# First score group of an attention and expert kernel from float32 projections

## The edit

The first group takes real heads 0, 2, 4 and 6, whose rows stand at partitions 0, 32, 64 and 96 of the float32 projection; each score is a float32 product of 16 rows, and two heads are made as a pair. ScalarE writes the first k and q projections as float32, q in two halves. The selecting matrices and their products go, and so does the early split on VectorE; GpSimd makes these parts now, for the stores alone. Heads are dealt to groups in even and odd order. VectorE builds the first mask tiles, in steps -11 to -9 and 2. The second q projection is emptied at step 4 rather than at step 1. One product with the identity is added in each of steps 4 to 8. The ring of score tiles has 15 places, where it had 13.

```diff
@@ -31,29 +31,23 @@
...
 Q_PART = [0, 0, 0, 1, 1, 2]
-K_PART = [0, 1, 2, 0, 1, 0]
 PAIR_RUNS = [(0, 3), (3, 5), (5, 6)]
...
 QK_RING = 3
-SP_RING = 13
+SP_RING = 15
 PT_SETS = 5
...
-WARM = {"start": 15}
-
-
-BY_TENSOR = 2
-
-
-START = [(-15, "xT", 0, "act", 4), (-15, "xT", 1, "act", 5), (-13, "k", 0, "act", 3), (-11, "q", 0, "act", 6),
-         (-10, "sk", 0, "act", 3), (-9, "sk", 1, "act", 4), (-8, "q", 1, "dve", 0), (-7, "sq", 0, "act", 5),
-         (-6, "sq", 1, "act", 6)]
-START_LATER = [(4, "k", 1, "dve"), (6, "v", 0, "dve"), (8, "v", 1, "dve"), (11, "v", 2, "dve"), (14, "v", 3, "dve")]
+WARM = {"first group": 1, "start": 15}
+
+
+START = [(-15, "xT", 0, "act", 4), (-15, "xT", 1, "act", 5), (-13, "k", 0, "act", 3), (-11, "q", 0, "act", 6)]
+START_LATER = [(1, "q", 1, "dve"), (3, "k", 1, "dve"), (5, "v", 0, "dve"), (7, "v", 1, "dve"), (9, "v", 2, "dve"), (11, "v", 3, "dve")]
 PROJECTIONS = [6, 8, 12, 15, 39, 42, 55, 57, 60, 63]
...
@@ -207,8 +201,9 @@
...
         am = [am0, sb("am1", [P, QT, S], F32, att)]
-        qs = [sb(f"qs{i}", [96, 4, S], BF16, att) for i in range(QK_RING)]
-        ks = [sb(f"ks{i}", [96, 4, S], BF16, att) for i in range(QK_RING)]
+        qs = [sb(f"qs{i}", [P if i == 0 else 96, 4, S], BF16, att) for i in range(QK_RING)]
+        ks = [sb(f"ks{i}", [P if i == 0 else 96, 4, S], BF16, att) for i in range(QK_RING)]
+        first_qk = [t[0][:, 0:2, :].rearrange("p a s -> p (a s)").bitcast(F32) for t in (qs, ks)]
         va = [va0, sb("va1", [P, QT, H, 32], F32, att)]
...
@@ -404,7 +399,6 @@
...
         s_am0 = sem("first_am_by_vector")
-        s_sel = sem("selectors_ready")
         s_bqk = sem("qk_bias_in")
...
@@ -421,8 +415,7 @@
...
         s_bqs = sem("scaled_query_bias")
-        s_high0 = sem("first_high_parts_ready")
-        s_parts0 = sem("first_low_parts_ready")
+        s_q0 = sem("first_queries_ready")
         s_parts = sem("parts_ready")
...
@@ -492,7 +485,23 @@
...
-            eng.wait_ge(*((s_parts0, 4 - 2 * n) if n < 2 else (s_parts, n - 1)))
+            eng.wait_ge(s_parts, (2, 1)[n] if n < 2 else n + 1)
+
+        def head(g, j):
+
+            return 8 * (g // 2) + g % 2 + 2 * j
+
+        def unit(h, qt):
+
+            return 8 * (h // 2) + 2 * qt + h % 2 if h < 4 else 4 * h + qt
+
+        def head_of(u):
+
+            return 2 * (u // 8) + u % 2 if u < 16 else u // 4
+
+        def tile_of(u):
+
+            return u % 8 // 2 if u < 16 else u % 4
...
@@ -502,9 +511,6 @@
...
-        selectors = [t[:, :].bitcast(BF16)[:, 0:3 * BY_TENSOR * 6 * DH].rearrange("p (k h c d) -> p k h c d", k=3, h=BY_TENSOR, d=DH)
-                     for t in (sp[SP_RING - 4], sp[SP_RING - 3])]
-
         def bank(j):
...
@@ -531,7 +537,8 @@
...
                 if b:
-                    sp.wait_ge(s_am, QT * b + qt - 3)
+                    n = QT * b + qt - 2
+                    sp.wait_ge(*((s_am0, n - 1) if n < 4 else (s_am, n - 3)))
                 to, signal, _ = mask_place(b, qt)
...
@@ -550,11 +557,11 @@
...
                     sp.wait_ge(s_score, 16 * (G - QK_RING + 1))
-                lo_h = 0 if G else BY_TENSOR
-                sp.dma_start(qs[G % QK_RING][:, lo_h:4, :], q_d[b, 4 * g + lo_h:4 * g + 4].rearrange("h k d t -> (k d) h t")).then_inc(s_qkin[G % QK_RING], 16)
+                heads = slice(head(g, 0), head(g, 3) + 1, 2)
+                sp.dma_start(qs[G % QK_RING][0:96, :, :], q_d[b, heads].rearrange("h k d t -> (k d) h t")).then_inc(s_qkin[G % QK_RING], 16)
                 for lo, hi in PAIR_RUNS:
-                    src = k_d[b, 4 * g + lo_h:4 * g + 4, 0:hi - lo].rearrange("h k d t -> (k d) h t")
-                    sp.dma_start(ks[G % QK_RING][DH * lo:DH * hi, lo_h:4, :], src).then_inc(s_qkin[G % QK_RING], 16)
+                    src = k_d[b, heads, 0:hi - lo].rearrange("h k d t -> (k d) h t")
+                    sp.dma_start(ks[G % QK_RING][DH * lo:DH * hi, :, :], src).then_inc(s_qkin[G % QK_RING], 16)
...
@@ -582,8 +589,7 @@
...
                     store_parts(0, 0)
-                    for G in range(2):
-                        load_qk(G)
+                    load_qk(1)
                     load_adj(1)
...
@@ -660,16 +666,6 @@
...
             pool.memset(gate[:, :, E:32], 0.0).then_inc(s_setup, 1)
-            for t in (sp[SP_RING - 4], sp[SP_RING - 3]):
-                i = pool.memset(t[:, :], 0.0)
-            link(i)
-            pool.wait_ge(s_ident, 1)
-            picked = ident[:, 0:BY_TENSOR * DH].rearrange("p (h d) -> p h d", d=DH)
-            for kind, (lo, hi) in enumerate(PAIR_RUNS):
-                pool.tensor_copy(selectors[0][:, kind, :, lo:hi, :], picked.unsqueeze(2).to_broadcast([P, BY_TENSOR, hi - lo, DH]))
-            for c, kind in enumerate(K_PART):
-                last = pool.tensor_copy(selectors[1][:, kind, :, c, :], picked)
-            last.then_inc(s_sel, 1)
             for i in range(2):
...
@@ -687,11 +683,10 @@
...
                     pool.wait_ge(s_stored[n % 2], 16 * STORES[n % 2] * (n // 2))
-                if n in (2, 3):
-                    wait_job(pool, ("sq", "sk")[n % 2], 0, BY_TENSOR - 1)
                 q, p = q32[n % 2], parts[n % 2]
-                link(pool.tensor_copy(p[:, 0, :], q[:, :]))
-                link(pool.tensor_tensor(q[:, :], q[:, :], p[:, 0, :], ALU.subtract))
+                whole = first_qk[n] if n < 2 else q
+                link(pool.tensor_copy(p[:, 0, :], whole[:, :]))
+                link(pool.tensor_tensor(q[:, :], whole[:, :], p[:, 0, :], ALU.subtract))
                 link(pool.tensor_copy(p[:, 1, :], q[:, :]))
...
@@ -699,9 +694,7 @@
...
                 pool.wait_ge(signal, count)
-                if b == 0:
-                    pool.wait_ge(s_adj0[qt], 16)
-                elif qt == 0:
+                if qt == 0:
                     pool.wait_ge(s_adj, 16 * b)
...
@@ -766,9 +759,7 @@
...
                 if s == -1:
-                    for qt in range(2):
-                        build_am(0, qt)
-                    for k in range(2, 4):
+                    for k in (1, 0, 2, 3):
                         split(0, k)
...
@@ -836,8 +827,6 @@
...
                     i = act.activation(xlnT[:, j.i, :], m[:, :], ACT.Copy)
-                if j.kind in ("sk", "sq"):
-                    i = act.activation((qs, ks)[j.kind == "sk"][0][:, j.i, :], m[0:6 * DH, :], ACT.Copy)
                 if j.kind == "aT":
...
@@ -848,8 +837,11 @@
...
                     bias, scale = (bqk[:, 1, 0:1], 1.0) if n else (bq_scaled[:, 0:1], -1.0 / DH ** 0.5)
-                    act.activation(parts[n][:, 0, :], m[:, :], ACT.Identity, bias=bias, scale=scale).then_inc(s_high0, 1)
-                    i = act.activation(q32[n][:, :], m[:, :], ACT.Identity, bias=bias, scale=scale)
+                    for at in range(0, S, S if n else S // 2):
+                        i = act.activation(first_qk[n][:, at:at + (S if n else S // 2)], m[:, at:at + (S if n else S // 2)],
+                                           ACT.Identity, bias=bias, scale=scale)
+                        if n == 0 and at == 0:
+                            i.then_inc(s_q0, 1)
                 i.then_inc(s_done["act"], 1)
...
@@ -988,12 +980,14 @@
...
             def add_mask(u):
-                b, qt = u // BATCH_STEPS, u % 4
+                b, qt = u // BATCH_STEPS, tile_of(u)
                 dve.wait_ge(s_score, u + 1)
-                if u % BATCH_STEPS < QT:
-                    dve.wait_ge(*((s_am0, u - 1) if 2 <= u < QT else (s_am, QT * b + qt + 1 - 2 * (b > 0))))
+                if u < 2 * QT and u % 2 == 0:
+                    dve.wait_ge(s_am0, qt + 1)
+                if b and u % BATCH_STEPS < QT:
+                    dve.wait_ge(s_am, QT * (b - 1) + qt + 1)
                 if u >= SP_RING:
-                    dve.wait_ge(s_tr, 4 * ((u - SP_RING) // 4 + 1))
+                    dve.wait_ge(s_tr, 4 * (head_of(u - SP_RING) + 1))
                 dve.tensor_tensor_reduce(sp[u % SP_RING][:, :], ps_s[u % 3][:, :], am[b % 2][:, qt, :], 1.0, LARGEST,
...
@@ -1021,7 +1015,7 @@
...
                 dve.wait_ge(signal, count)
-                dve.wait_ge(s_adj0[2], 16)
+                dve.wait_ge(s_adj0[min(qt, 2)], 16)
                 link(dve.tensor_scalar(m[:, :], m[:, :].bitcast(I32), 0.0, MASKED, ALU.is_equal, ALU.mult))
...
@@ -1066,7 +1060,7 @@
...
                     link(dve.reciprocal(rc[:, :, :], mm[:, :, :, DH]))
-                    last = dve.tensor_tensor(o_sb[:, :, 64 * i:64 * i + 64].rearrange("p q (j d) -> p q j d", d=DH),
+                    last = dve.tensor_tensor(o_sb[:, :, P * (i // 2):P * (i // 2) + P].rearrange("p q (j r d) -> p q j r d", r=2, d=DH)[:, :, :, i % 2, :],
                                              mm[:, :, :, 0:DH], rc[:, :, :].unsqueeze(3).to_broadcast([P, QT, 4, DH]), ALU.mult)
...
@@ -1077,17 +1071,6 @@
...
                 last.then_inc(s_done["dve"], 1)
-
-            def first_low_parts(kind):
-
-                n = int(kind == "k")
```

(71 more changed lines are left out.)

## The computation

```python
def heads(x, W, bias):
    y = jnp.einsum('bse,ef->bsf', x, W.T) + bias
    return y.reshape(b, s, H, D).transpose(0, 2, 1, 3)
Q, K, V = heads(query, Wq, bq), heads(key, Wk, bk), heads(value, Wv, bv)
scores = jnp.einsum('bhqd,bhkd->bhqk', Q, K) / jnp.sqrt(jnp.float32(D))
scores = scores + adj[None, None, :, :]
scores = jnp.where(mask == 0, jnp.float32(-jnp.inf), scores)
weights = jax.nn.softmax(scores, axis=-1)
out = jnp.einsum('bhqk,bhkd->bhqd', weights, V)
...
x = x + attention(_layernorm(x), ctx, ctx, adj, mask, ...)
x = x + expert_ffn(_layernorm(x), ...)
```

## Where the time went without the edit

| what | before |
|---|---|
| time, median of 3 runs | 742.24 us (739.91 to 742.6) |
| the profiled execution: its time, its span | 741.64 us, 739.6 us |
| granted TensorE clock, mean | 0.99 |
| TensorE matmul busy | 704.5 us, 95% of the span |
| VectorE busy | 600.8 us, 81% |
| ScalarE busy | 491.2 us, 66% |
| GpSimd busy | 241.9 us, 33% |
| VectorE mask and minimum, mean of 256 | 685 ns |
| ScalarE exponent, mean of 256 | 723 ns |
| TensorE score product in bfloat16, mean of 256 | 382 ns |

### Its profile

One profiled execution on the slowest core, in us unless ns is written; L12 is line 12 of the kernel. 1 busy time (PEld: TensorE's weight loads), 2 busy tenths in 40 slices (PEclk: granted clock), 3 DMA queues, 4 the chain that ended last, 5 costly groups with the idle time before them and its releaser, 6 DMA issues.

```text
span 739.6 us, 14847 instructions
## 1 busy us (share of the span) xinstructions
PE 704.5 (95%) x5234; PEld 565.4 (76%) x5234; DVE 600.8 (81%) x1432; ACT 491.2 (66%) x828; POOL 241.9 (33%) x235
## 2 busy tenths in 40 slices
PE   7789999999999999998899998999999999999994
PEld 5455665656665666665677788999999999999994
DVE  4888998899789898985789729888888888888752
ACT  3688898878887898893421126666666666666641
POOL 7429607270445500024101211333333333333322
PEclk9999999999999999999999999999999999999997
DMA  7683555242452314000600147777777767777522
GB/s 259 193 227 107 150 157 133 76 132 55 138 147 65 76 41 129 30 1 1 199 30 1 44 167 221 208 204 204 205 204 207 202 200 199 199 200 204 166 43 28
DMA packets 78380, 100.80 MB, mean 136 GB/s; under 512 B 5744, under 2 KB 55280, under 8 KB 78320
## 3 DMA queue, kind: packets, MB, share of 16 engines
q1 hardware_dynamic: 72176, 91.65, 41.6%
q0 software_dynamic: 6144, 8.39, 6.5%
HBM read 82.20 MB, written 17.83 MB: 135 GB/s over the span
## 4 chain that ended last, share of the span: by engine, by line
PE 73%; DVE 12%; ACT 6%; issue 5%; POOL 1%; DMA 1%; SPq 1%; DVEq 0%; POOLq 0%; ACTq 0%
PE ps_t L1352 8%; PE ps_t L1442 7%; PE ps_t L1444 7%; PE ps_t L1443 7%; PE ps_u L1363 6%; PE ps_s L1335 5%; PE ps_s L1557 4%; PE ps_s L1556 4%; PE ps_s L1558 4%; ACT sp L823 3%; PE ps_m L1352 3%; PE ps_u L1444 2%; PE ps_u L1442 2%; PE ps_u L1443 2%; DVE sp L997 2%
## 5 line engine op out<-in xcount | busy, mean ns | idle before, releaser
L823 ACT ACTIVATE sp<-sp,mn 128x512 f32<-128x512 f32 x256 | 181.5, 723 | 40.1 <-DVE mn L997 39.3
L997 DVE CUSTOM_DVE_ANT_0 sp<-ps_s,am 128x512 f32<-128x512 f32 x256 | 172.0, 685 | 26.8 <-PE ps_s L1335 26.0
L1352 PEld LDWEIGHTS ps_t<-ident,sp 128*128 128x128 f32 x776 | 91.9, 141 | 54.6 <-issue 20.7
L1352 PE MATMUL ps_t<-ident,sp 128*128 128x128 f32 x776 | 117.8, 276 | 2.9 <-DVE pt L1005 1.1
L1442 PE MATMUL ps_t<-x_hi,w_hi 128*128 128x256 f32 x384 | 111.4, 290 | 0.8 <-DVE x L1105 0.5
L1444 PE MATMUL ps_t<-x_hi,w_lo 128*128 128x256 f32 x384 | 108.9, 284 | 0.0
L1443 PE MATMUL ps_t<-x_lo,w_hi 128*128 128x256 f32 x384 | 108.9, 284 | 0.0
L794 POOL DMA_INDIRECT xg<-xn_rows,idx x32 | 40.4, 1262 | 208.0 <-DVE wt L1265 203.1
L1335 PE MATMUL ps_s<-ks,qs 96*128 96x512 bf16 x256 | 97.4, 382 | 3.7 <-DMA ks<-k_parts 1.9
L963 ACT ACTIVATE gl<-ps_t 128x256 f32<-128x256 f32 x96 | 36.9, 384 | 78.1 <-PE ps_t L1444 77.1
L368 DVE TENSOR_TENSOR w_lo<-raw,w_hi 128x1024 fp32r<-128x1024 f32 x64 | 77.9, 1218 | 0.0
(11 more groups left out here) (260 smaller groups left out, 1545.9 us busy)
## 6 DMA issues: line engine op xcount, KB each, us to landing
raw<-in_WgT SPq DMA_DIRECT2D x32, 512.0 KB, 3.8
raw<-in_WuT SPq DMA_DIRECT2D x32, 512.0 KB, 3.8
wd<-in_WdT SPq DMA_DIRECT2D x32, 512.0 KB, 4.3
q_stacks<-parts SPq DMA_DIRECT2D x48, 128.0 KB
qs<-q_stacks SPq DMA_DIRECT2D x15, 384.0 KB, 4.5
mk<-in_mask SPq DMA_DIRECT2D x14, 256.0 KB, 5.8
k_parts<-parts SPq DMA_DIRECT2D x24, 128.0 KB
am<-in_adj SPq DMA_DIRECT2D x3, 1024.0 KB, 7.5
```

The lines of the kernel that those rows point to most:

```text
L823: act.activation(sp[u % SP_RING][:, :], sp[u % SP_RING][:, :], ACT.Exp, bias=mn[:, u % SP_RING:u % SP_RING + 1], scale=-1.0).then_inc(s_ex ...
L997: dve.tensor_tensor_reduce(sp[u % SP_RING][:, :], ps_s[u % 3][:, :], am[b % 2][:, qt, :], 1.0, LARGEST, ALU.add, ALU.min, mn[:, u % SP_RIN ...
L1352: i = pe.transpose(turn_bank[s][:, P * qt:P * qt + P], sp[(4 * h + qt) % SP_RING][:, P * kt:P * kt + P], ident[:, :])
```

## Measured

The kernel needs nearly the same time, 0.23% more.

The changed kernel took 743.48 us (median of 20 runs, 741.77 to 745.23) against 741.57 us for the kernel before (20 runs, 739.83 to 743.39). The ratio is 1.0023, with a 95% interval from 1.0014 to 1.0032: the change costs about 1.7 us by this ratio. The profiled execution took 743.45 us, its span is 741.7 us against 739.6 us.

The account below looks back on a forecast made before the run. The first 40 us were taken to decide: 7.5 us removed, against float32 pairs (4 us), second q projection and mask builds added, put unit 17 3.6 us sooner, a gain that persists; 738.6 us predicted, range 735.5 to 741.5.

Parts of the forecast that it names:

- the standing of VectorE in the first sixteen units: First sixteen score units: 20 us of VectorE work was counted, leaving about 0.3 us for VectorE to stand.
- The first masked score comes 5.3 us sooner, at 15.2: Opening: without early splits, picking products and evictions, the first masked score stands near 15.2 us instead of 20.5.
- The gap at the ninth unit goes: Ninth score unit, which waited for stacks coming back from memory: the 2.2 us gap goes, 7.5 us gained in all.
- The pairs overlap and take 0.95 us: First group's float32 score products: two row groups overlap, about 0.95 us a pair; eight pairs add 4 us of TensorE.
- The second group's stacks are not late: Second score group: GpSimd splits q by 20.1 us; after stores and load its stacks are there at about 31 us.
- Unit 17 at 35.5: First score unit of the second group: with 19 us TensorE and 20 us VectorE work, near 35.5, 3.6 us sooner.
- What is gained at unit 17 persists: After unit 17: the 3.6 us gain lasts to the end, as TensorE work follows without a fixed date.
- The strongest way to slower: Opening: pairs in turn, 1.7 us each, 6 us more TensorE, lower clock; unit 17 at 41. Slower by over 0.5%: 0.08.

## Afterwards

### Why the prediction was wrong

The main cause of the loss: the change makes GpSimd split the first k and q, which VectorE had split before. Through GpSimd's queue this delays the reciprocal root of the second batch's normalisation, and with it VectorE, until 36.45 us. VectorE stands 2.87 us there and TensorE 3.48 us; before, VectorE stood 0.28 us. The prediction had counted GpSimd's queue only for the time of the stacks. With nothing changed but the order of two splits and their stores (q before k), the ratio went from 1.0023 to 0.9980. With the score pairs cut from 1.13 to 0.39 us (in bfloat16) and the splits left alone, VectorE stood 6.19 us at the same place and the ratio was 1.0035. With 2.63 us of copies put ahead of the root in the kernel before, it took 1.0039 of its time.

The wait explains why the kernel got slower, and not the whole miss. With q first the kernel was 0.2% faster, where 0.5% was predicted. The rest is a second term, the standing of VectorE in the first sixteen units, which was taken as about 0.3 us and measured 4.7 us (below).

Point by point, the prediction of 738.6 us:

- *The first masked score comes 5.3 us sooner, at 15.2.* It came at 16.88, 3.6 us sooner. The score product was on time (13.77), but VectorE builds three mask tiles first, and two of their subtractions took 1.52 and 1.53 us instead of 0.69 us while GpSimd worked. With GpSimd's splits of the first k and q cut they took 0.69 us and the first masked score ran at 15.56. Little of this gain lasted: at the thirteenth unit 0.3 us of it was left.
- *The gap at the ninth unit goes.* It did; the group needs nothing from memory any more.
- *The pairs overlap and take 0.95 us.* 1.13 us by the modelled end, 1.06 us to the next instruction: overlapped, as argued. In bfloat16 the thirteenth unit was reached 3.1 us sooner, 1.2 us of that already there at the first unit, so the float32 pairs cost some 2 to 3 us by then (an estimate: how much of the 1.2 us would have lasted is not known). In the changed kernel this lay wholly inside the wait for the root.
- *The second group's stacks are not late.* Right: q was split at 20.98 (20.1 was said), its load was issued at 27.5, and unit 17 did not wait for it.
- *Unit 17 at 35.5.* This step failed, in two of its terms; unit 17 ran at 41.23. GpSimd was counted only as the maker of the stacks. Its next tasks were left out: the wait until the six stores of q have landed (6.66 us idle), two more splits of 3.7 us each, and behind them the root, which VectorE cannot pass. With the first two splits cut, unit 17 ran at 39.02, so 2.2 us of the miss of 5.7 us are GpSimd's. The other 3.5 us are mostly the gaps. The prediction had 20 us of VectorE work and unit 17 some 20.3 us behind the first masked score, which leaves 0.3 us for VectorE to stand. With the two splits cut, no wait for the root and the clock at 1.00, sixteen units took 23.9 us (15.56 to 39.49). VectorE worked 19.3 us of them, close to what was said, and stood 4.7 us, nearly all of it waiting for TensorE; the longest wait, 1.88 us, was for the third pair. The kernel before took 20.1 us and VectorE stood 1.2 us of them. The prediction added up each engine's work. It did not follow the turns: a pair waits for masks of earlier units, and the next masks then wait for the pair and for the projection that TensorE runs ahead of it.
- *What is gained at unit 17 persists.* The rule held, with the sign turned: the first value product is 1.1 us late, and the work at 429 us is still 1.0 us late (429.0 against 428.0 for the first turned gather). In the profiled pair another 1.0 us is added by the experts. There VectorE's chain came later, and the granted clock in the eight microseconds from 448 was 0.57 after (the first of these two lines) and 0.79 before (the second):

```profile
448.00:456.00 8.00, 6.40 (x45) 6.40 (x46) 8.00 (x12) 5.40 (x9) 0.00 (x0) 0.57 0.58 181
```

```profile
448.00:456.00 8.00, 7.50 (x63) 7.30 (x64) 7.93 (x17) 5.74 (x10) 0.54 (x1) 0.79 0.62 190
```

Whether that second microsecond belongs to the change or to these two executions stays open. The interval of the ratio, 1.0 to 2.4 us, holds either.

- *The strongest way to slower was pairs in turn and a lower clock, 744 us.* The time (743.48 us) and unit 17 (41.23 us, where 41 was said) were close to that by luck: the pairs overlapped, and the clock was 1.00 through the opening of the profiled run.

The clock is a rival that the ratios leave in. The mean granted clock was 0.9886 over the changed kernel's 20 runs, 0.9901 and 0.9909 over the two sets of the kernel before whose clocks are on record, 0.9899 with q first, 0.9865 with the copies ahead of the root, 0.9850 with bfloat16 pairs alone and 0.9875 with both. A straight line through all 134 runs on record, with one slope for all kernels, gives 0.40 us for each 0.001 of mean clock. From that an estimate at one and the same clock:

| compared | difference at equal mean clock, us (95%) |
|---|---|
| the changed kernel against the kernel before | +0.7 (0.2 to 1.1) |
| q first against the changed kernel | -1.8 (-2.4 to -1.3) |
| bfloat16 pairs alone against the changed kernel | -0.8 (-1.4 to -0.2) |
| q first and bfloat16 pairs against q first | -1.6 (-2.2 to -0.9) |
| 2.63 us of copies ahead of the root, against the kernel before | +1.7 (1.1 to 2.3) |

So the delay through GpSimd's queue stays a cause when the clock is taken out. About 1 us of the measured loss goes with a lower clock, and whether the change brings that about is not shown. The float32 pairs cost about as much as the queue once the root is early, and less while it is late; there the shorter pairs also made the stand longer, during which the clock fell, so that the kernel as measured gained nothing by them.

What is also open: what the identity products of steps 4 to 8 do, since no run left them out.

### What to carry to other kernels

Work that is moved to an idle engine enters that engine's queue, and everything behind it moves too. So look for the small instruction further down that another engine needs, and for the waits in between that a store's landing sets; here the idle third engine held a root of 1.3 us that the whole pipeline passes through. When two blocks are handed to one queue, put first the one whose buffer that queue must overwrite first and whose stores take longest (here q, with six stores against three): that order alone moved the ratio by 0.4%. Sum each engine's queue, not only the two that look busy, and where two engines take turns, follow the turns: sums of work left out 4.7 us of standing here. And before two ratios are called alike, look at the mean clocks of their runs.

### What the runs showed of the hardware

A subtraction of two tiles in SBUF on VectorE took 1.52 and 1.53 us while GpSimd split, and 0.69 us with those splits cut; GpSimd's own subtraction ranged from 1.16 to 1.48 us. The Trainium skill, page "SBUF — State Buffer", section "Who interferes with whom", says that a VectorE instruction with two SBUF inputs contends with a GpSimd instruction that reads SBUF, and that the shared ports are an exclusive lock. The trace agrees: at 15.43 us 0.84 us was added, while a GpSimd subtraction ran from 15.19 to 16.41, and at 13.12 us 0.83 us, while one ran from 12.88 to 14.09. Both times VectorE ended some 0.14 us sooner than it would have by starting only when GpSimd was done.

TensorE's granted clock fell to its lower level (0.50) in the opening of five of the six experiments' profiles, for some 3 to 10 us: in three of them near 25 us, where TensorE had worked with gaps of at most 2.1 us, in the one with bfloat16 pairs alone during its stand of 8.18 us, and in the kernel before with the late root near 32 us and again near 42 us, after stands of 2.53 and 3.15 us. It did not fall in the opening of the changed kernel's profile, which had a stand of 3.48 us. So one profile does not show what the next execution of the same kernel pays: the changed kernel's 20 runs span 3.5 us, and the three with a mean clock of 0.994, where the others have 0.985 to 0.989, are its three shortest (741.77, 742.03 and 742.16 us).
